# Graph counts by blocks of 16 targets with broadcast comparisons, in a one-core graph, attention and expert layer

**Profiler page.** One profiled execution on the slowest core, in us unless ns is written; L12 is line 12 of the kernel. 1 busy time (PEld: TensorE's weight loads), 2 busy tenths in 40 slices (PEclk: granted clock), 3 DMA queues, 4 the chain that ended last, 5 costly groups with the idle time before them and its releaser, 6 DMA issues.

```text
span 776.3 us, 12270 instructions
## 1 busy us (share of the span) xinstructions
PE 699.3 (90%) x3759; PEld 450.8 (58%) x3760; DVE 456.4 (59%) x1388; ACT 232.4 (30%) x472; POOL 132.5 (17%) x191
## 2 busy tenths in 40 slices
PE   4888899999999999999999999999995499999934
PEld 2544455455555555555555788989783366676610
DVE  5538754278778787787854984353555233323336
ACT  2312211223233233232333333333342143344300
POOL 6055431000000000000000900020211110000064
PEclk9999999999999999999999999999996599999955
DMA  9600000073452707172555900010238695333467
GB/s 293 186 0 1 1 0 2 0 273 121 166 190 97 287 2 271 54 286 86 203 204 174 391 2 0 1 56 28 82 121 340 236 370 187 133 122 110 133 193 231
DMA packets 48883, 109.30 MB, mean 141 GB/s; under 512 B 6842, under 2 KB 6858, under 8 KB 46384
## 3 DMA queue, kind: packets, MB, share of 16 engines
q1 hardware_dynamic: 43616, 85.82, 30.7%
q0 software_dynamic: 4912, 20.60, 7.8%
q10 hardware_dynamic: 288, 2.10, 0.7%
HBM read 47.35 MB, written 61.16 MB: 140 GB/s over the span
## 4 chain that ended last, share of the span: by engine, by line
PE 79%; issue 5%; DVE 5%; POOL 4%; DMA 3%; ACT 2%; SPq 1%; POOLq 0%; DVEq 0%; ACTq 0%
PE bank L1284 12%; PE bank L1267 10%; PE bank L1435 7%; PE bank L1166 7%; PE bank L1235 7%; PE bank L1203 7%; PE bank L1448 6%; PE bank L1379 6%; PE bank L1322 6%; PE bank L1246 4%; PE bank L1307 4%; POOL arena L624 2%; PE bank L1406 2%; DMA arena<-in_wqkv 2%; DVE arena L887 1%
## 5 line engine op out<-in xcount | busy, mean ns | idle before, releaser
L887 DVE TENSOR_SCALAR arena<-iota,arena 125x128 f16<-125x128 f16 x392 | 113.2, 289 | 43.3 <-PE bank L1166 31.9
L889 DVE TENSOR_SCALAR arena<-iota,arena 125x320 f16<-125x320 f16 x392 | 120.3, 307 | 0.0
L698 ACT ACTIVATE arena<-bank 128x416 f32<-128x416 f32 (+1 forms) x120 | 62.3, 519 | 154.8 <-PE bank L1267 151.8
L1284 PE MATMUL bank<-arena 128*64 128x416 f32 (+1 forms) x480 | 97.2, 525 | 0.9 <-DVE arena L928 0.9
L928 DVE TENSOR_SCALAR arena<-bank 128x416 f32<-128x416 f32 (+1 forms) x120 | 68.1, 589 | 49.2 <-PE bank L1267 49.0
L1166 PE MATMUL bank<-arena 125*128 125x320 f16 x392 | 72.0, 302 | 8.7 <-DVE arena L889 8.5
L1235 PE MATMUL bank<-arena 128*128 128x416 f32 (+1 forms) x192 | 74.5, 537 | 2.7 <-DMA arena<-in_wqkv 1.4
L1435 PEld LDWEIGHTS bank<-arena 128*128 128x128 f32 x448 | 53.0, 198 | 20.7 <-issue 20.7
L1106 DVE COPY arena<-arena 128x1024 f32 x30 | 20.8, 694 | 74.5 <-issue 63.7
L1435 PE MATMUL bank<-arena 128*128 128x128 f32 x448 | 55.3, 283 | 9.9 <-issue 9.9
L1166 PEld LDWEIGHTS bank<-arena 125*128 125x128 f16 x392 | 32.4, 98 | 46.6 <-DVE arena L889 20.3
(11 more groups left out here) (228 smaller groups left out, 1171.4 us busy)
## 6 DMA issues: line engine op xcount, KB each, us to landing
slots<-arena SPq DMA_DIRECT2D x6, 5376.0 KB, 17.1
slots<-arena SPq DMA_DIRECT2D x2, 5120.0 KB, 16.5
arena<-in_ew POOLq DMA_DIRECT2D x9, 1024.0 KB, 7.0
arena<-slots SPq DMA_DIRECT2D x32, 256.0 KB, 2.8
slots<-arena SPq DMA_DIRECT2D x28, 256.0 KB, 2.0
arena<-in_ew SPq DMA_DIRECT2D x5, 1024.0 KB, 10.7
arena<-in_x SPq DMA_DIRECT2D x8, 512.0 KB, 6.9
arena<-in_gw SPq DMA_DIRECT2D x2, 2048.0 KB, 17.5
```

The costliest lines, as they stand in the source:

```text
L698: act.activation(probs[0:kt, s % NPB, 0, 0:n], bank[2 * (s % 2)][0:kt, 0:n], ACT.Relu).then_inc(p0_ready, 1)
L887: dve.tensor_scalar(ring[:, at_slot:at_slot + P], iota16[0:CE, 0:P], window_cols[:, i % WBUF, 1, k:k + 1], None, ALU.is_equal)
L889: dve.tensor_scalar(ring[:, at_slot + P:at_slot + OHW], iota16[0:CE, :], window_cols[:, i % WBUF, 0, k:k + 1], None, ALU.is_equal).then_in ...
L1284: ins = pe.matmul(bank[AV][DH * a:DH * a + DH, 0:n], v_sb[0:kt, t, h * DH:h * DH + DH], probs[0:kt, s % NPB, a, 0:n], start=(t == 0), stop ...
```

**Old kernel.**

| what | value |
|---|---|
| median of 3 runs | 781.33 us (780.14 to 784.73) |
| profiled execution, its own time | 778.04 us |
| profiled execution, span | 776.3 us |
| granted TensorE clock over the span | 0.952 |
| PE busy, whole span | 699.3 us (90%) |
| DVE busy, whole span | 456.4 us (59%) |
| chain that ended last, PE's share | 79% |
| PE / DVE busy, 60 to 100 us (projections) | 34.28 / 31.16 us of 40 |
| PE / DVE busy, 260 to 360 us (attention) | 99.76 / 79.95 us of 100 |
| granted clock, 260 to 360 us | 1.00 |

**Reference program.**

```python
xn = layernorm(x)                                        # x: 1250 x 512
neigh = segment_sum(xn[src], dst, 1250)                  # 40000 edges, sorted by dst
gnn = relu(((1 + eps) * xn + neigh) @ W1 + b1) @ W2 + b2 + xn
qkv = xn @ W_qkv.T                                       # 8 heads of 64
mix = (relu(q * 64**-0.5 @ k.T) @ v) @ W_out.T + b_out   # per head, no softmax
x = x + gnn + mix
x = x + top2_of_16_experts(layernorm(x))                 # router, 512 -> 256 -> 512, gelu
```

**Modification.** Windows have 16 targets instead of 32: 80 windows instead of 40, of 6 chunks usually, and the second one-hot matrix has 160 columns. The one-hot matrices of half a window (3 chunks) are made by two two-tensor comparisons with broadcast operands, instead of two comparisons with a scalar per chunk. The ring holds two windows instead of eight chunks, and the columns of eight windows instead of four are buffered. Two windows share a bank, and ScalarE copies both at once. The tests for spare chunks, four per 128 targets instead of two, stand before the neighbour products of four tiles instead of all before the last. The preparation of chunk bounds is adapted to 80 windows.

```diff
-WD = 32
+WD = 16
 NW = NT * P // WD
 WPG = P // WD
 WCOL = NT * WD
-RING = 8
-WBUF = 4
+RING = 2
+WBUF = 8
 OHW = P + WCOL
+RW = max(-(-EDGES * WD // (N * CE)) + 1, 1) * OHW
-USUAL = [-(-EDGES * min(WD, N - w * WD) // (N * CE)) + 1 for w in range(NW)]
+USUAL = [-(-EDGES * max(0, min(WD, N - w * WD)) // (N * CE)) + 1 for w in range(NW)]
 FIRST = [sum(USUAL[:w]) for w in range(NW + 1)]
+HALVES = [sorted({0, n // 2}) for n in USUAL]
+BEFORE = [sum(len(h) for h in HALVES[:w]) for w in range(NW + 1)]
...
+        def window_at(w):
+            return bank[AW[w // 2 % 2]][:, w % 2 * WCOL:w % 2 * WCOL + WCOL]
...
-        PREP, FROM, EARLY = 4, 8, 8
-        EVERY = 3.35
+        PREP, FROM, EARLY = 4, 8, 16
+        EVERY = 1.675
...
                 made = int(start(w) + k * (start(w + 1) - start(w)) / USUAL[w])
-                dve_after[made].append(("pair", w, k))
-                if w % 2 == 0 and k == USUAL[w] - 1:
-                    held = ("pair", w, k)
-                elif w % 2 == 1 and k == 0:
-                    pe_after[used(made)] += [("pair", w, k), held]
-                    act_after[used(made) + 1].append(("window", w - 1))
-                else:
-                    pe_after[used(made)].append(("pair", w, k))
+                if k in HALVES[w]:
+                    dve_after[made].append(("window", w, HALVES[w].index(k)))
+                pe_after[used(made)].append(("pair", w, k))
             if w % 2 == 1:
-                act_after[used(made) + 1].append(("window", w))
+                act_after[used(made) + 1].append(("windows", w // 2))
...
-            for _, what, i in sorted([(start(max(w - 2, 0)), "cols", w) for w in range(NW)]
+            for _, what, i in sorted([(start(max(w - 4, 0)), "cols", w) for w in range(NW)]
...
-            def do(what, i, k=0):
-                if what == "pair":
-                    if k == 0:
+            def do(what, i, half=0):
+                if what == "window":
+                    k0 = HALVES[i][half]
+                    n = (HALVES[i][half + 1] if half + 1 < len(HALVES[i]) else USUAL[i]) - k0
+                    if half == 0:
                         dve.wait_ge(cols_ready, i + 1)
-                    q = FIRST[i] + k
-                    if q >= RING:
-                        dve.wait_ge(onehots_used, q - RING + 2)
-                    at_slot = (q % RING) * OHW
-                    dve.tensor_scalar(ring[:, at_slot:at_slot + P], iota16[0:CE, 0:P],
-                                      window_cols[:, i % WBUF, 1, k:k + 1], None, ALU.is_equal)
-                    dve.tensor_scalar(ring[:, at_slot + P:at_slot + OHW], iota16[0:CE, :],
-                                      window_cols[:, i % WBUF, 0, k:k + 1], None,
-                                      ALU.is_equal).then_inc(onehots_ready, 1)
+                    if i >= RING:
+                        dve.wait_ge(onehots_used, FIRST[i - RING] + min(k0 + n, USUAL[i - RING]))
+                    hot = ring[:, i % RING * RW + k0 * OHW:i % RING * RW + (k0 + n) * OHW].rearrange(
+                        "p (k c) -> p k c", c=OHW)
+                    for c, of in ((slice(0, P), 1), (slice(P, OHW), 0)):
+                        width = c.stop - c.start
+                        ins = dve.tensor_tensor(
+                            hot[:, :, c], iota16[0:CE, 0:width].unsqueeze(1).to_broadcast([CE, n, width]),
+                            window_cols[:, i % WBUF, of, k0:k0 + n].unsqueeze(2).to_broadcast([CE, n, width]),
+                            ALU.is_equal)
+                    ins.then_inc(onehots_ready, 1)
...
-                return pe.matmul(bank[AW[w % 2]][:, 0:WCOL], of[:, at_slot:at_slot + P],
+                return pe.matmul(window_at(w), of[:, at_slot:at_slot + P],
                                  of[:, at_slot + P:at_slot + OHW], start=start, stop=stop, skip_group_check=True)
             def count_pair(w, k):
-                if k == 0 and w >= 2:
-                    pe.wait_ge(window_saved, w - 1)
-                q = FIRST[w] + k
-                pe.wait_ge(onehots_ready, q + 1)
-                product(w, ring, (q % RING) * OHW, k == 0, k == USUAL[w] - 1).then_inc(onehots_used, 1)
+                if k == 0 and w % 2 == 0 and w >= 4:
+                    pe.wait_ge(window_saved, w // 2 - 1)
+                if k in HALVES[w]:
+                    pe.wait_ge(onehots_ready, BEFORE[w] + HALVES[w].index(k) + 1)
+                product(w, ring, w % RING * RW + k * OHW, k == 0, k == USUAL[w] - 1).then_inc(onehots_used, 1)
...
-                if t == NT - 1:
-                    for w in range(g * WPG, g * WPG + WPG, 2):
-                        spare_sums(w)
+                if t >= NT - WPG and (t - NT + 1) % 2 == 0:
+                    spare_sums(g * WPG + WPG - NT + t - 1)
```

More of the change, by code:

```diff
@@ L127, in layer @@
         marks = at(A_T + 2400, [2, NW, CJ], parts=CP)
-        marks2 = at(A_T + 3700, [2 * NW], parts=CP)
-        val_f = at(A_T + 4400, [500], parts=CP)
-        ring = at(RINGB, [RING * OHW // 2], parts=CE).bitcast(f16)
+        marks2 = at(A_T + 5000, [2 * NW], parts=CP)
+        val_f = at(A_T + 5700, [500], parts=CP)
+        ring = at(RINGB, [RING * RW // 2], parts=CE).bitcast(f16)
         src_i, dst_i, hi_i, lo_i, win_i, off_i = (
@@ L134, in layer @@
         NCP = NC + max(USUAL)
-        window_cols = at(RINGB + RING * OHW * 2, [WBUF, 2, max(USUAL)], parts=CE)
+        window_cols = at(RINGB + RING * RW * 2, [WBUF, 2, max(USUAL)], parts=CE)
         val = at(VALB, [NCP], parts=CE)
@@ L217, in layer @@
         last5 = sb("last5", [CP, CJ])
-        mincol = sb("mincol", [CP, 1])
+        mincol = sb("mincol", [NW, 2])
         minrow = sb("minrow", [1, 2 * NW])
@@ L517, in window_columns @@
                 if w >= WBUF:
-                    pool.wait_ge(onehots_ready, FIRST[w - WBUF + 1])
+                    pool.wait_ge(onehots_ready, BEFORE[w - WBUF + 1])
                 n = USUAL[w]
@@ L646, in graph @@
                 for what, i in act_after[turn]:
[L647 to L650, removed]
+                    if what == "windows":
+                        act.wait_ge(onehots_used, FIRST[2 * i + 2])
+                        g, c = 2 * i // WPG, 2 * i % WPG * WD
+                        if c == 0 and g >= 2:
                             act.wait_ge(neigh_ps, g - 1)
-                        act.activation(a_t[:, g % 2, :, (i % WPG) * WD:(i % WPG + 1) * WD],
-                                       bank[AW[i % 2]][:, 0:WCOL].rearrange("p (b d) -> p b d", b=NT),
+                        act.activation(a_t[:, g % 2, :, c:c + 2 * WD].rearrange("p b (a d) -> p b a d", a=2),
+                                       bank[AW[i % 2]][:, 0:2 * WCOL].rearrange("p (a b d) -> p b a d", a=2, b=NT),
                                        copy).then_inc(window_saved, 1)
@@ L820, in _ @@
             dve.wait_ge(consts_ready, 2)
-            dve.tensor_single_scalar(win_i, dst_i, 5, op=ALU.arith_shift_right)
+            dve.tensor_single_scalar(win_i, dst_i, 4, op=ALU.arith_shift_right)
             dve.tensor_single_scalar(off_i, dst_i, WD - 1, op=ALU.bitwise_and)
@@ L847, in _ @@
             dve.wait_ge(mins_ps, 1)
-            dve.tensor_reduce(mincol[:, :], bank[AW[0]][0:2 * NW, 0:CP], X, ALU.min).then_inc(mincol_ready, 1)
+            dve.tensor_reduce(mincol[:, :], bank[AW[0]][0:NW, 0:2 * CP].rearrange("w (a p) -> w a p", a=2), X,
+                              ALU.min).then_inc(mincol_ready, 1)
             dve.wait_ge(min_ps, 1)
@@ L855, in _ @@
             link(dve.tensor_tensor(minrow[:, NW:2 * NW], minrow[:, NW:2 * NW], minrow[:, 0:NW], ALU.subtract))
-            for of, usual in ((minrow[:, NW:2 * NW - 1], USUAL[0]), (minrow[:, 2 * NW - 1:2 * NW], USUAL[NW - 1])):
+            full = N // WD
+            for of, usual in ((minrow[:, NW:NW + full], USUAL[0]), (minrow[:, NW + full:NW + full + 1], USUAL[full]),
+                              (minrow[:, NW + full + 1:2 * NW], USUAL[NW - 1])):
                 last = dve.tensor_scalar(of, of, float(1 - usual), 0.0, ALU.add, ALU.max)
@@ L1146, in lay_out_edges @@
                     pe.wait_ge(marks_ready, 1)
-                    pe.transpose(bank[AW[0]][0:2 * NW, 0:CP], marks2, ident[0:CP, 0:CP]).then_inc(mins_ps, 1)
+                    for a in range(2):
+                        ins = pe.transpose(bank[AW[0]][0:NW, a * CP:(a + 1) * CP], marks2[:, a * NW:(a + 1) * NW],
+                                           ident[0:CP, 0:CP])
+                    ins.then_inc(mins_ps, 1)
                 elif part == 1:
                     pe.wait_ge(mincol_ready, 1)
-                    pe.transpose(bank[NB][0:1, 0:CP], mincol[:, :], ident[0:CP, 0:CP]).then_inc(min_ps, 1)
+                    for a in range(2):
+                        ins = pe.transpose(bank[NB][0:1, a * NW:(a + 1) * NW], mincol[:, a:a + 1], ident[0:NW, 0:NW])
+                    ins.then_inc(min_ps, 1)
                 elif part == 2:
@@ L1194, in neighbours @@
```

(2 more changed lines are left out.)

**Outcome.** The kernel now needs 1.5% less time.

The changed kernel takes 769.70 us as the median of four runs (767.35 to 773.43), the kernel before 780.74 us beside it: ratio 0.985, 95% interval 0.9821 to 0.988. The profiled execution took 767.46 us, with a span of 765.3 us and a mean granted clock of 0.950 (0.952 before). So 11 us are gone.

A forecast was written before the change was run, and what follows sets the result against it. The prediction took TensorE to set the time in attention (busy 99.76 of 100 us), provided VectorE (79.95) did not become the limit. Sum: 781 - 20 for the products + 10 given back = 771 us, range 760 to 785.

The forecast's parts named there:

- The products: TensorE, mostly in stages it fills: 392 count products, about 54 us, become 471 narrower ones, 33 us; 20 us less.
- VectorE gets no relief: VectorE's one-hot comparisons: 1.04 us a half block, 4.2 us per 32 targets against 3.8 us, about 10% more.
- given back: Attention and projections: TensorE waits for VectorE return 5 us of the gain in each, 10 us in the sum.
- How it comes back in attention: Light step pairs with three halves: 1.16 us relu plus 3.1 us comparisons exceed about 3.8 us; TensorE waits; 5 us.
- How it comes back in the projections: Projections, where VectorE also splits x: the coarser comparisons give back 5 us.
- The spread tests, no term: Spare-chunk branches on TensorE, spread over the tiles: should be hidden, so they add nothing to the sum.
- The way to slower: Attention's light pairs: comparisons of 1.5 us a half make VectorE the limit, giving back about 25 us: 786 us; slower 0.19.

**Why the prediction of 771 us held.**

The main cause of the measured 11 us (780.74 to 769.70 us) is that a count product on TensorE now takes 0.071 us instead of 0.137 us, in an attention stage that TensorE fills: about 20 us less. VectorE's comparisons, which did not become cheaper, took back more than half of it, 11.5 us. Two smaller gains, of 1.1 and 1.3 us, lay outside the forecast; that its sum came this close is in part luck.

- **The products, 20 us less.** The forecast was 392 products of 0.137 us against 471 of 0.071 us. The step measured 0.071 us. Issuing every product twice took 794.22 us, where the kernel before took 782.63 us, so their stream does set the time. A 16-bit weight load did not limit 160 columns. The Trainium skill ("TensorE: Matmul & The Clock Gate", "Back-to-back issue gap") gives about 81 ns between matmuls of 128 columns with their weight loads; here 160 columns took 71 ns, and the measurement decides.
- **VectorE gets no relief.** The forecast was 1.04 us per half block (three chunks), 10% more per 32 targets; it measured 1.06 us. The size was right, but its working was not: the row that it was scaled from, 0.69 us for 512 elements, gives 0.52 and 0.65 us in proportion, not 0.47 and 0.57 us. The two comparisons do last 0.55 and 0.65 us, but each begins about 0.08 us before the one ahead of it ends. The Trainium skill ("VectorE: DVE Perf Modes", "The perf-mode tier table") says that a two-tensor operation runs at its base rate with fp32 and up to twice that with bf16; the measured rate with one float32 operand, 0.65 us for 480 elements beside 0.69 us for 512 of float32 alone, agrees with the base rate. With one comparison per chunk and matrix instead of the broadcasts the kernel took 771.16 us, at the same ratio to the kernel before: the broadcast half blocks carry none of the gain.
- **11.5 us given back, 6.8 in attention and 4.7 in the projections.** The forecast was 5 and 5. By the products attention should lose 315 x 0.137 - 378 x 0.071 = 16.3 us. It lost 10.6 (274.6 to 264.0 us), but 1.1 of these are the shorter wait for the output weights at its end, so 6.8 came back. The projections and v should lose 77 x 0.137 - 93 x 0.071 = 3.9 us and gained 0.8, so 4.7 came back. With two thirds of the comparisons left out the kernel took 755.61 us: all that the comparisons cost, with the waits that the kernel before had already, is 14 us.
- **How it comes back in attention: a step that left something out.** The forecast was that a pair of steps without neighbour products ends late where three half blocks precede it, because relu and comparisons exceed 3.8 us. Against the shortest pair with the same TensorE work (3.47 us without neighbour products), four such pairs lose 0.3 to 0.65 us, 2.2 us together; four others lose at most 0.15 us. Seven pairs behind the residual sums of 128 targets, 1.5 us of VectorE, lose 0.2 to 1.35 us, 4.3 us together: 2.9 us in three that have three half blocks as well, the two worst of 5.35 and 5.32 us among them, and 1.4 us in four with two. I had left these sums out of the mechanism. They do not cost this by themselves: with two thirds of the comparisons left out and the sums kept, the two worst pairs take 4.00 and 3.93 us.
- **How it comes back in the projections: another step that missed.** The forecast named VectorE's splitting of x. The long waits stand behind GpSimd's splitting of q and k, which stops VectorE, and at the first products: two half blocks took 8.44 us instead of 2.1 us, TensorE stood still for 3.28 us, and its next eight matmuls took 5.64 us instead of 3.01 us at a granted clock of 0.52, near the lower of its two levels, 1.2 of 2.4 GHz. The kernel before had stalls of this kind too (2.7 us the longest), and all waits for comparisons there grew only from 8.5 to 9.6 us. The larger part of the loss is the clock: the same 192 matmuls of the projections took 77.8 us instead of 74.5 us, at a granted clock of 0.95 over the projections instead of 0.98. The Trainium skill ("SBUF — State Buffer", "SBUF: two separate sides") says that VectorE and GpSimd share one port pair as an exclusive lock, which a VectorE operation with two SBUF inputs and a GpSimd operation that reads SBUF each hold for the whole instruction; the trace agrees: two of the four comparisons lasted 3.18 and 3.17 us beside GpSimd operations of 3.15 and 3.11 us, where 0.55 us is usual.
- **The spread tests, no term.** The forecast was that the tests for spare chunks, four per 128 targets and one at a time, are hidden. They are: no neighbour product waits for them. That they would be hidden in a row as well, as I expected later, was wrong. With the four tests together the kernel took 785.45 us, slower than before: TensorE stood still for up to 3.03 us where they are and then ran at a granted clock of 0.50 to 0.66. So under the zero fills the narrower blocks need the spreading to pay, though spreading the two tests of the kernel before changed nothing (ratio 1.000).
- **The way to slower** assumed comparisons of 1.5 us a half block; they took 1.06 us.
- **Outside the sum, 2.4 us less.** The wait for the output weights at the end of attention became 1.1 us shorter, because a VectorE operation no longer ran beside a GpSimd one; it is as short in the kernel before with its tests apart, so it comes with the timing and not with the blocks. The stage behind attention was 1.3 us shorter, less than it differs among the profiles of the changed kernel and its variants (346.9 to 350.7 us).

The standstill at the tests is not explained by a fetch of instructions, which I had supposed. TensorE's queue loads each test's count into a register: 0.87 to 0.97 us a load under the zero fills, 0.30 us without them. The Trainium skill ("Runtime: NRT & Kernel Launch", "Instruction fetch mechanics") says that a taken branch to a target that is not yet loaded must wait for a DMA of its page; no such wait shows here, as the branches of four tests took 0.20 to 0.32 us with the fills and without. With the fills moved ahead of attention the kernel took 772.95 us, with gaps of at most 0.53 us there. Why a register load is slower beside the fills is not shown.

**What to carry to other kernels.**

Where TensorE bounds a stage, shrink the moving side of its products until the other engine's price appears, and reckon that price by stage and by burst: a VectorE load that averages 80% (before) or 87% (after, 260 to 360 us) hides pairs of steps in which its queue is late. A finer tiling multiplies the runtime tests as well; put them one at a time between long matmuls, and away from bulk DMA. A standstill of TensorE of 2.6 to 3.0 us cost another 1.5 to 3 us over its pair of attention steps and the next, beside the kernel with the tests spread, because the clock fell; after one of 2.63 us in the projections of the kernel before it stayed at 1.00 (71.7 to 77 us).

**What the hardware showed.**

- Four tests in a row, each with its spare path skipped, stopped TensorE for 3.03, 2.66, 2.56 and 1.01 us under a DMA share of about 1, and for at most 0.58 us in attention otherwise. The loads of their counts into registers took 0.87 to 0.97 us beside the DMA traffic and 0.30 us without it.
- After a standstill of 3.03 us the granted clock was 0.66 over the next 5 us, and eight matmuls of the values took 2.46 us instead of 1.62.
- VectorE and GpSimd stop each other in both directions: in attention a GpSimd copy with a median of 0.196 us lasted up to 2.2 us beside VectorE's two-tensor comparisons.
- Sums of instruction lengths mislead where instructions overlap: the comparisons add up to 233.5 us before and 186.6 us after, while VectorE as a whole was busy for 456.4 and 469.4 us.
